# A four-layer graph network on one core: the last layer's own branch moved beside the gather, its end cut into node batches, and the SchNet end's exponentials gathered into one pass

## Chip, cores and metric

One core of a Trainium2 chip runs the whole network in one launch. The metric is device time in microseconds (us). TensorE (PE) multiplies matrices, VectorE (DVE) and ScalarE (ACT) do elementwise work, GpSimd (POOL) writes the descriptors of indirect gathers, SyncE (SP) starts plain DMAs.

## The reference, cut to what matters

3125 nodes with 64 features, 53125 edges sorted by destination. Four layers (GAT, SchNet, transformer, and a low/high/own mix), each followed by a residual sum and a layernorm. The change touches the end of the second and the whole of the fourth:

```python
# layer 2 (SchNet), after the sum over edges; ssp(x) = softplus(x) - log 2
out = ssp(agg @ Wc.T + bc) @ Wp.T + bp
x = _layernorm(x + out)
...
# layer 4
def _spmm(w, src, dst, h, n):
    return jax.ops.segment_sum(w[:, None] * h[src], dst, num_segments=n)
h_low = jax.nn.relu(_spmm(w_low, src, dst, x @ W_low, n))
h_high = jax.nn.relu(_spmm(w_high, src, dst, x @ W_high, n))
h_mlp = jax.nn.relu(x @ W_mlp)
feats = jnp.concatenate([h_low @ av_low, h_high @ av_high, h_mlp @ av_mlp], axis=1)
logits = jax.nn.sigmoid(feats) @ att_vec / 3.0
att = jax.nn.softmax(logits, axis=1)
out = 3.0 * (att[:, 0:1] * h_low + att[:, 1:2] * h_high + att[:, 2:3] * h_mlp)
x = _layernorm(x + out)
```

## The kernel before

Each engine's program is written out by hand and the engines meet at semaphores. A `Block` is a stretch in which every engine has its own program; at its end all engines meet. Nodes stand as 25 tiles of 128 rows; seven *node batches* are six times four tiles and one of a single tile (`batches`). Edges stand in tiles of 128 and are gathered in 55 groups of eight tiles (440 gathers of 128 rows each).

Layer 4 in four parts. `aggregate` (line 377): POOL gathers the source rows of the edges from a table in HBM (line 312) one behind the other, ACT scales each gathered tile by its two edge weights into `messages` (line 412, 16 instructions a group, two groups of buffers), DVE compares destinations with the lane number to get one-hot matrices (line 350), and PE adds one-hot times message into PSUM (line 375). PSUM's seven banks are opened and closed with zero matmuls (`frame_sums`, line 360). DVE then copies the sums out (`take_sums`, line 370). `dense` (lines 189, 201, 220, 233) turns the sums and the node rows and multiplies them by the three weights at once. A block of 34 DVE instructions over all nodes at once (lines 2201 to 2225) makes the three heads, their mix and the sum. `layernorm` (289 to 297) and `store` (152) follow. Each part is a Block of its own.

The SchNet end (the Block at line 1859 and on) runs over the seven node batches: PE turns the sums (1891), ACT copies them out (1946), PE multiplies by `Wc` (1901), ACT makes the softplus from `Abs`, `Exp` and `Ln` (1955, 1957, 1959), DVE joins it (`hidden`, 1988), PE turns the result (1912), ACT copies it (1967), PE multiplies by `Wp` (1919), DVE adds and centres (`centre`, 1996 to 2004). Its edge sums open and close with four zero matmuls of the same `frame_sums`.

The program code of the functions touched:

Of the kernel before, what the change touches and what calls it, by code (L numbers as in the profile page):

```python
# [56 lines left out]
def build(nc, a, out):  # L57

    with ExitStack() as ctx:
# [112 lines left out]
        def dense_programs(sources, weights, dest, take=None):  # L172
# [5 lines left out]
            xT = view(x_all, S * X1 - 2 * 3 * 512, 2, 3, 512)  # L178
# [198 lines left out]
        def aggregate(weight, table):  # L377
# [3 lines left out]
            acc = view(arena, 3584, KN, W)  # L381
# [5 lines left out]
            with nc.Block() as block:  # L387
                pool_gathers(block, table, gathered)

                @block.tensor  # L390
                def _(pe):
                    frame_sums(True)
# [8 lines left out]
                    frame_sums(False).then_inc(done, 1)  # L401

                @block.scalar
                def _(act):
                    for g in range(REAL):
# [8 lines left out]
                        last.then_inc(ready, 1)  # L414

                @block.vector
# [1436 lines left out]
        logs = view(x_all, 8000, 2, 256)  # L1853
        acc_T, u_T = view(x_all, 9000, 2, 512), view(x_all, 10100, 2, 512)
# [4 lines left out]
        with nc.Block() as block:  # L1859
# [24 lines left out]
            def _(pe):  # L1884
# [9 lines left out]
                def first_product(b):  # L1894
                    i, nj = batches[b]
                    pe.wait_ge(turned_sb.sem, turned_sb0 + b + 1)
                    if b >= 2:

                        pe.wait_ge(normed.sem, normed0 + b - 1)
                    for j in range(nj):  # L1900
                        last = nc.tensor.matmul(ps[:, 2 + b % 2, j * D:(j + 1) * D], acc_T[0:X1, b % 2, j * P:(j + 1) * P], Wc,
# [3 lines left out]
                def second_product(b):  # L1905
# [5 lines left out]
                    for j in range(nj):  # L1911
                        last = nc.tensor.transpose(ps[0:X1, 4 + b % 2, j * P:(j + 1) * P], u[:, i + j, :], ident[:, :])
# [11 lines left out]
                for b in range(len(batches)):  # L1924
# [3 lines left out]
                    if b:  # L1928
                        second_product(b - 1)
                second_product(LAST)  # L1930
# [8 lines left out]
            def _(act):  # L1939
# [8 lines left out]
                def softplus_of(b):  # L1948
                    i, nj = batches[b]
                    log = logs[:, b % 2, 0:nj * D]  # L1950
                    act.wait_ge(product.sem, product0 + b + 1)
                    if b >= 2:

                        act.wait_ge(normed.sem, normed0 + b - 1)
                    nc.scalar.activation(log, ps[:, 2 + b % 2, 0:nj * D], ACT.Abs).then_inc(softplus.sem, 1)
                    act.wait_ge(softplus.sem, softplus0 + b * 3 + 1)
                    nc.scalar.activation(log, log, ACT.Exp, scale=-1.0).then_inc(softplus.sem, 1)
                    act.wait_ge(softplus.sem, softplus0 + b * 3 + 2)
                    nc.scalar.activation(log, log, ACT.Ln, bias=half, scale=0.5).then_inc(softplus.sem, 1)

                def copy_hidden(b):
# [5 lines left out]
                    nc.scalar.copy(u_T[0:X1, b % 2, 0:nj * P], ps[0:X1, 4 + b % 2, 0:nj * P]).then_inc(turned_sb2.sem, 1)  # L1967
# [14 lines left out]
            def _(dve):  # L1982
                v = Vector(dve)

                def hidden(b):
                    i, nj = batches[b]
                    dve.wait_ge(softplus.sem, softplus0 + b * 3 + 3)
                    V.scalar_tensor_tensor(out=u[:, i:i + nj, 0:D], in0=ps[:, 2 + b % 2, 0:nj * D].rearrange("p (k d) -> p k d", d=D),
                                           scalar=0.0, in1=logs[:, b % 2, 0:nj * D].rearrange("p (k d) -> p k d", d=D),
# [200 lines left out]
        acc = aggregate(ew, table5)  # L2190
        h_all = view(x_all, 5 * KN * D, KN, 3 * D)
        hs = [h_all[:, :, n * D:(n + 1) * D] for n in range(3)]
        dense([acc, xw], [Wlh, Wm], h_all)
        feats = small[:, 0:3 * KN].rearrange("p (n k) -> p n k", n=3)
        logits = small[:, 3 * KN:6 * KN].rearrange("p (n k) -> p n k", n=3)
        extra = view(msg, 0, 2, KN)
        y = node[3]

        def steps(v, ask):
            for m in range(3):  # L2200
                v[V.tensor_scalar(hs[m], hs[m], 0.0, None, ALU.max)]
                v[V.tensor_tensor(node[4], hs[m], av[:, m:m + 1, :].to_broadcast([P, KN, D]), ALU.mult)]
                v[V.tensor_reduce(feats[:, m, :], node[4], AX, ALU.add)]
            ask()

            for j in range(3):
                v[V.tensor_scalar(logits[:, j, :], feats[:, 0, :], att[:, j:j + 1], None, ALU.mult)]
                for i in range(1, 3):
                    v[V.scalar_tensor_tensor(out=logits[:, j, :], in0=feats[:, i, :], scalar=att[:, 3 * i + j:3 * i + j + 1],
                                             in1=logits[:, j, :], op0=ALU.mult, op1=ALU.add)]  # L2210
            v[V.tensor_scalar(logits, logits, 1.0 / 3.0, None, ALU.mult)]
            top, tot = extra[:, 0, :], extra[:, 1, :]
            v[V.tensor_tensor(top, logits[:, 0, :], logits[:, 1, :], ALU.max)]
            v[V.tensor_tensor(top, top, logits[:, 2, :], ALU.max)]
            v[V.tensor_tensor(logits, logits, top.unsqueeze(1).to_broadcast([P, 3, KN]), ALU.subtract)]
            ask()
# [4 lines left out]
            v[V.tensor_tensor(logits, logits, tot.unsqueeze(1).to_broadcast([P, 3, KN]), ALU.mult)]  # L2221
            v[V.tensor_copy(y, xw)]
            for m in range(3):
# [58 lines left out]
```

## Time and profile before

| | |
|---|---|
| median of 3 runs | 4075.83 us (4068.1 to 4082.1) |
| the profiled execution | 4067.61 us |
| its span, first to last instruction | 4065.7 us |
| busy: PE, DVE, ACT, POOL | 58%, 49%, 44%, 62% of the span |
| mean granted TensorE clock | 0.624 of full speed |

A row of the timeline has start, duration, engine, line, operation, what it writes and reads, how many instructions were merged, and in brackets how long the engine sat idle before it and what ended that. PEld is the load of weights, which runs beside PE. A matmul in f32 shows as two rows.

### The profile page before, as it was taken

The numbers are of one execution on the slowest core, as the hardware profiler recorded it, in microseconds if no ns is written. First come the engines' busy times: TensorE is split into PE (matmuls) and PEld (weight loads), VectorE is DVE, ScalarE is ACT, GpSimd is POOL, SyncE is SP. The second block draws the span as 40 slices with busy tenths as digits, with TensorE's granted clock in tenths as the row PEclk, the third lists the DMA queues.
The fourth block names the chain that finished last, engine by engine and source line by source line (L and its number), as shares of the span: only waits on it lengthen the run. The fifth ranks groups of instructions, "written<-read, shape, count | busy, mean of one in ns | idle before, by whom it ended". The sixth has DMA issues, their size and how long they took to land. (4 is left out here: it accounts for less than half of the span.)

```text
span 4065.7 us, 49403 instructions
## 1 busy us (share of the span) xinstructions
PE 2372.4 (58%) x11270; PEld 1843.0 (45%) x11270; DVE 1997.4 (49%) x6251; ACT 1794.8 (44%) x4610; POOL 2537.6 (62%) x2653
## 2 busy tenths in 40 slices
PE   4477777211566748888864467775477774333344
PEld 2244444210455637666653355564355553333332
DVE  3488888511354636555535345565345564111115
ACT  1365554122453419988850045550045552333331
POOL 0777773067777417777726777746777754777760
PEclk8677777555555555555555578885577876565566
DMA  2454542132554312222202234332233331111110
GB/s 79 136 145 139 143 139 73 35 92 68 146 148 142 127 42 57 54 52 52 52 11 68 59 110 128 122 109 60 59 110 128 122 112 33 27 27 27 27 23 8
DMA packets 251827, 334.62 MB, mean 82 GB/s; under 512 B 90392, under 2 KB 145562, under 8 KB 251561
## 3 DMA queue, kind: packets, MB, share of 16 engines
q1 hardware_dynamic: 160040, 199.58, 15.0%
q0 software_dynamic: 91520, 131.96, 13.7%
q8 instruction: 111, 1.82, 0.2%
q14 instruction: 156, 1.27, 0.1%
HBM read 278.21 MB, written 53.08 MB: 81 GB/s over the span
## 5 line engine op out<-in xcount | busy, mean ns | idle before, releaser
L572 POOL DMA_INDIRECT x_all<-table,src_i x1760 | 1691.6, 961 | 930.8 <-issue 529.7
L312 POOL DMA_INDIRECT x_all<-table,src_i x880 | 841.0, 956 | 464.1 <-issue 267.6
L729 PE MATMUL ps<-x_all,arena 128*128 128x272 f32 (+1 forms) x1760 | 568.1, 484 | 208.2 <-DVE arena L1008 113.2
L729 PEld LDWEIGHTS ps<-x_all,arena 128*128 128x128 f32 x1760 | 403.9, 291 | 344.5 <-DVE x_all L972 161.3
L784 ACT ACTIVATE work<-x_all,score 128x65 f32<-128x65 f32 x1760 | 429.7, 335 | 235.8 <-PE ps L729 191.6
L350 DVE TENSOR_SCALAR arena<-lane,dsel 128x128 f32<-128x128 f32 x1320 | 283.9, 302 | 448.7 <-PE ps L375 445.6
L729 PE MATMUL ps<-work,arena 128*128 128x130 f32 x1760 | 347.1, 351 | 210.7 <-DVE x_all L1008 179.2
L658 PE MATMUL ps<-arena 128*128 x2640 | 365.5, 264 | 168.3 <-DVE x_all L854 112.7
L375 PE MATMUL ps<-arena 128*128 128x128 f32 x880 | 206.0, 428 | 343.6 <-ACT arena L412 343.6
L729 PEld LDWEIGHTS ps<-work,arena 128*128 128x128 f32 x1760 | 292.3, 240 | 249.2 <-DVE x_all L1008 211.1
L658 PEld LDWEIGHTS ps<-arena 128*128 128x128 bf16 x2640 | 267.0, 102 | 273.3 <-issue 194.1
L412 ACT ACTIVATE arena<-x_all,score 128x64 f32<-128x64 f32 x880 | 215.9, 333 | 345.6 <-DMA x_all<-table,src_i 345.6
L375 PEld LDWEIGHTS ps<-arena 128*128 128x128 f32 x880 | 191.0, 329 | 359.9 <-issue 359.9
L1008 DVE TENSOR_TENSOR arena<-arena,ps 128x272 f32 (+1 forms) x880 | 281.4, 326 | 108.5 <-PE ps L729 79.1
L854 DVE TENSOR_TENSOR x_all<-ps,x_all 128x520 f32<-128x520 f32 x220 | 143.6, 695 | 358.9 <-DMA x_all<-table,src_i 263.6
L1008 DVE TENSOR_TENSOR x_all<-x_all,ps 128x130 f32 x880 | 238.8, 288 | 103.7 <-PE ps L729 69.4
L375 PE MATMUL ps<-x_all,arena 128*128 128x65 f32 x880 | 201.9, 421 | 95.5 <-DVE x_all L1818 94.1
L801 ACT COPY work<-ps 128x256 f32<-128x256 f32 (+13 forms) x32 | 11.2, 349 | 531.8 <-PE ps L671 531.8
L375 PEld LDWEIGHTS ps<-x_all,arena 128*128 128x128 f32 x880 | 191.8, 330 | 105.5 <-issue 105.5
L754 ACT ACTIVATE arena<-arena,minus_lane 128x1024 bf16<-128x1024 bf16 x110 | 125.1, 1137 | 217.6 <-DMA arena<-dst_in_block 217.6
L654 PE MATMUL ps<-arena 128*128 x880 | 113.1, 184 | 168.6 <-DVE x_all L848 132.1
L847 DVE TENSOR_REDUCE work<-ps 128x64 f32<-128x192 f32 (+1 forms) x110 | 29.4, 267 | 349.3 <-DMA x_all<-table,src_i 309.1
(320 smaller groups left out, 3341.8 us busy)
## 6 DMA issues: line engine op xcount, KB each, us to landing
arena<-onehots SPq DMA_DIRECT2D x110, 512.0 KB
x_all<-table,src_i POOLq DMA_INDIRECT x2640, 2.5
arena<-dst_in_block SPq DMA_DIRECT2D x110, 256.0 KB, 3.7
onehots<-arena SPq DMA_DIRECT2D x55, 512.0 KB, 2.7
arena<-onehots_turned SPq DMA_DIRECT2D x110, 256.0 KB
onehots_turned<-arena SPq DMA_DIRECT2D x55, 256.0 KB, 3.3
arena<-ea_in SPq DMA_DIRECT2D x440, 32.0 KB
score<-flags SPq DMA_DIRECT2D x104, 32.0 KB
```

The lines of the kernel that those rows point to most:

```text
L312: pool.indirect_dma_start(out=xa[:, n, 0:D], out_offset=None, in_=table, in_offset=bass.IndirectOffsetOnAxis(ap=src_i[:, n:n + 1], axis=0) ...
L350: last = V.tensor_scalar(onehots_of[:, j, :], lane[:, :], dsel[:, n0 + j:n0 + j + 1], None, ALU.is_equal)
L375: return nc.tensor.matmul(at[:, bass.ds(place, row.shape[1])], onehot, row, start=False, stop=False)
L412: last = nc.scalar.activation(messages[:, g % 2 * G + j, h * D:(h + 1) * D], xa[:, g * G + j, 0:D], ACT.Copy, scale=weight[:, g * G + j, h ...
L572: pool.indirect_dma_start(out=xr[:, n % (held * G), 0:width], out_offset=None, in_=table, in_offset=bass.IndirectOffsetOnAxis(ap=src_i[:, ...
L654: last = nc.tensor.matmul(ps[:, g % 2, j * 3 * H:(j + 1) * 3 * H], ohT[:, g % SLOTS, j * P:(j + 1) * P], node_rows, start=True, stop=True)
L658: last = nc.tensor.matmul(ps[:, j // 2, (j % 2) * 256:(j % 2) * 256 + F], ohT[:, g % SLOTS, j * P:(j + 1) * P], node_rows[:, k * F:(k + 1) ...
L729: nc.tensor.matmul(ps[:, STEP_BANK + n % BANKS, 0:W], oh[:, s % 2, j * P:(j + 1) * P], row, start=True, stop=True).then_inc(done, 1)
L754: nc.scalar.activation(ohT[:, g % SLOTS, :], ohT[:, g % SLOTS, :], ACT.Abs, bias=minus_lane[:, :]).then_inc(measured, 1)
L784: last = nc.scalar.activation(messages[:, s % 2, j, h * X1:(h + 1) * X1], xr[:, n % (held * G), :], ACT.Copy, scale=sc[:, n, h:h + 1])
L854: last = V.tensor_tensor(prod.rearrange("p (b j) (h x) -> p b j h x", j=2, h=H)[:, :, j], ps[:, 0:4, j * 256:j * 256 + F].rearrange("p b ( ...
L1008: V.tensor_tensor(at, at, ps[:, STEP_BANK + n % BANKS, 0:W], ALU.add).then_inc(summed, 1)
```

## The change

What it does, in its parts:

- `frame_sums` multiplies zeros in bf16 (one pass) instead of f32; it serves the SchNet layer (four matmuls at the start, four at the end) and layer 4 (seven and seven).
- The own branch of layer 4 (node rows times `W_mlp`, relu, its head) is made inside the gather's Block: PE, ACT and DVE run it ahead of their loops over the groups.
- Behind the loops, in the same Block, the end of layer 4 runs over the seven node batches: DVE copies the sums out by bank; PE turns a batch (`turn`) and multiplies it by the two weights; ACT copies and applies relu; DVE makes the two heads. After sigmoid, mix and softmax, ACT scales low and own parts, DVE scales the high part, adds, and normalises batch by batch; SP stores each batch.
- The SchNet end makes `Abs` and `Exp` of all batches first, then `Ln` of each followed by the second product. Its first products get four banks of PSUM, its second turns share banks 0 and 1.

```diff
             for n in range(4 if narrow else -(-KN // 4)):
-                last = nc.tensor.matmul(ps[:, n, :], zeros, xs[0:1, 0:8, 0:D], start=start, stop=not start)
+                nothing = zeros.bitcast(BF16)
+                last = nc.tensor.matmul(ps[:, n, :], nothing[:, 0:P], nothing[:, 0:256].unsqueeze(1).to_broadcast([1, 2, 256]), start=start, stop=not start)
...
                 @block.tensor
                 def _(pe):
+                    first[0](pe)
+                    pe.wait_ge(taken.sem, first_taken)
                     frame_sums(True)
...
                     frame_sums(False).then_inc(done, 1)
+                    ending[0](pe)
...
                 @block.scalar
                 def _(act):
+                    first[1](act)
...
                 @block.vector
                 def _(dve):
+                    first[2](dve)
+                    own_feature(dve)
...
                     dve.wait_ge(done, REAL + 1)
-                    take_sums(acc)
-            return acc
+                    ending[2](dve)
...
                 copy_sums(0)
                 for b in range(len(batches)):
                     if b < LAST:
                         copy_sums(b + 1)
-                    softplus_of(b)
+                    exponential(b)
+                for b in range(len(batches)):
+                    nc.scalar.activation(log_of(b), log_of(b), ACT.Ln, bias=half, scale=0.5).then_inc(softplus.sem, 1)
                     if b:
                         copy_hidden(b - 1)
                 copy_hidden(LAST)
...
+        def own_feature(dve):
+            v = Vector(dve)
+            dve.wait_ge(taken.sem, first[3])
+            v[V.tensor_scalar(h_own, h_own, 0.0, None, ALU.max)]
+            v[V.tensor_tensor(own_scaled, h_own, av[:, 2:3, :].to_broadcast([P, KN, D]), ALU.mult)]
+            v[V.tensor_reduce(feats[:, 2, :], own_scaled, AX, ALU.add)]
...
+            turn(0)
+            for b, (i, nj) in enumerate(batches):
+                if b < LAST:
+                    turn(b + 1)
+                pe.wait_ge(turned_sb.sem, turned_sb0 + b + 1)
...
+                    last = nc.tensor.matmul(ps[:, 1 + b % 2, j * P:(j + 1) * P], rows_T[:, b % 2, j * P:(j + 1) * P], Wlh[:, 0:2 * D],
+                                            start=True, stop=True)
...
+            act.wait_ge(to_act.sem, to_act0 + 3)
+            for b, (i, nj) in enumerate(batches):
+                for k in range(i, i + nj):
+                    nc.scalar.activation(h_own[:, k, :], h_own[:, k, :], ACT.Copy, scale=logits[:, 2, k:k + 1])
+                    last = nc.scalar.activation(h_pair[:, k, 0:D], h_pair[:, k, 0:D], ACT.Copy, scale=logits[:, 0, k:k + 1])
+                last.then_inc(low_taken.sem, 1)
+                if b:
+                    root(b - 1)
...
+            for b, (i, nj) in enumerate(batches):
+                at = slice(i, i + nj)
+                high = h_pair[:, at, D:2 * D]
+                v[V.tensor_tensor(high, high, logits[:, 1, at].unsqueeze(2).to_broadcast([P, nj, D]), ALU.mult)]
+                v[V.tensor_tensor(y[:, at, :], xw[:, at, :], high, ALU.add)]
+                dve.wait_ge(low_taken.sem, b + 1)
+                v[V.tensor_tensor(y[:, at, :], y[:, at, :], h_pair[:, at, 0:D], ALU.add)]
+                v[V.tensor_tensor(y[:, at, :], y[:, at, :], h_own[:, at, :], ALU.add)]
+                v[V.tensor_reduce(mean[:, at], y[:, at, :], AX, ALU.add)]
+                v[V.tensor_scalar(mean[:, at], mean[:, at], 1.0 / D, None, ALU.mult)]
+                v[V.tensor_tensor(y[:, at, :], y[:, at, :], bc(mean[:, at].unsqueeze(2), nj, D), ALU.subtract)]
+                v[V.tensor_tensor(squares[:, at, :], y[:, at, :], y[:, at, :], ALU.mult)]
+                v[V.tensor_reduce(var[:, at], squares[:, at, :], AX, ALU.add)]
+                V.tensor_scalar(var[:, at], var[:, at], 1.0 / D, EPS, ALU.mult, ALU.add).then_inc(last_out.sem, 1)
+                if b:
+                    end_scale(dve, v, b - 1)
+            end_scale(dve, v, LAST)
```

ACT in the SchNet end. Before, the second and third batch: L1955 is `Abs`, L1957 `Exp`, L1959 `Ln`, L1946 and L1967 are copies out of PSUM.

```order
L1946 COPY x_all<-ps 65x512
L1955 ACTIVATE x_all<-ps 128x256
L1957 ACT_TABLE_LOAD
L1957 ACTIVATE x_all<-x_all 128x256
L1959 ACT_TABLE_LOAD
L1959 ACTIVATE x_all<-x_all,wbuf 128x256
L1967 COPY x_all<-ps 65x512
```

Each batch loads a table twice. Now, from the first batch on (L1965 `Abs`, L1967 `Exp`, L1957 the first copy):

```order
L1957 COPY x_all<-ps 65x512 x2
L1965 ACTIVATE x_all<-ps 128x256
L1967 ACT_TABLE_LOAD
L1967 ACTIVATE x_all<-x_all 128x256
L1957 COPY x_all<-ps 65x512
L1965 ACTIVATE x_all<-ps 128x256
L1967 ACTIVATE x_all<-x_all 128x256
```

The second batch has no load. The place where the second pass begins (L1984 `Ln`, L1976 the second copy):

```order
L1965 ACTIVATE x_all<-ps 128x64
L1967 ACTIVATE x_all<-x_all 128x64
L1984 ACT_TABLE_LOAD
L1984 ACTIVATE x_all<-x_all,wbuf 128x256 x2
L1976 COPY x_all<-ps 65x512
L1984 ACTIVATE x_all<-x_all,wbuf 128x256
L1976 COPY x_all<-ps 65x512
```

Fourteen table loads became two, and every `Ln` with its copy moved behind the last `Exp`.

PE at the start of the gather's Block. Before, the zero matmuls stood first (L360), then the first group (L339 reads its places, L375 adds):

```order
L390 UNCONDITIONAL_BRANCH
L360 MATMUL ps<-xs,zeros 128x512 x7
L339 TENSOR_LOAD step_i
L375 ISA
L375 MATMUL ps<-arena 128x128
```

Now the own branch stands ahead of them (L189 turns, L201 multiplies); its last rows:

```order
L189 MATMUL ps<-ident,xs 64x128 x4
L201 MATMUL ps<-wbuf,work 128x64 x4
L189 MATMUL ps<-ident,xs 64x128 x4
L201 MATMUL ps<-wbuf,work 128x64 x4
L189 MATMUL ps<-ident,xs 64x128
L201 MATMUL ps<-wbuf,work 128x64 x5
L361 MATMUL ps<-zeros 128x512 x7
L339 TENSOR_LOAD step_i
```

25 turns and 25 products came in ahead of the first group.

DVE behind the loop. Before, the sums are copied out (L370), a Block ends, and `dense` copies its products (L233):

```order
L350 TENSOR_SCALAR arena<-lane,dsel 128x128 x440
L370 COPY arena<-ps 128x512 x6
L370 COPY arena<-ps 128x128
L387 UNCONDITIONAL_BRANCH
L168 UNCONDITIONAL_BRANCH
L233 COPY x_all<-ps 128x384 x12
L233 COPY x_all<-ps 128x192
```

The copies of `dense` are gone from DVE. Now, from the loop on: L2287 copies the sums, L2291 and L2293 make the heads of a batch, and after the mix each batch is ten instructions (L2317 to L2327) and two of scaling (L2336, L2337):

```order
L350 TENSOR_SCALAR arena<-lane,dsel 128x128 x440
L2287 COPY arena<-ps 128x512 x6
L2287 COPY arena<-ps 128x128
L2291 TENSOR_TENSOR x_all<-x_all,score 128x512
L2293 TENSOR_REDUCE small<-x_all 128x4x2
```

The Block no longer ends between the two. Then a later batch, the second or a following one:

```order
L2317 TENSOR_TENSOR x_all<-x_all,small 128x4x64
L2318 TENSOR_TENSOR x_all<-xs,x_all 128x256
L2320 TENSOR_TENSOR x_all<-x_all 128x256
L2321 TENSOR_TENSOR x_all<-x_all,arena 128x256
L2322 TENSOR_REDUCE work<-x_all 128x4
L2323 TENSOR_SCALAR work<-work 128x4
L2324 TENSOR_TENSOR x_all<-x_all,work 128x256
L2325 TENSOR_TENSOR x_all<-x_all 128x256
L2326 TENSOR_REDUCE work<-x_all 128x4
L2327 TENSOR_SCALAR work<-work 128x4
L2336 RECIPROCAL work<-work 128x4
L2337 TENSOR_TENSOR xs<-x_all,work 128x4x64
```

Instructions over all 25 tiles (128x1600) became pieces of four tiles (128x256).

## Rows read from the trace of the kernel before

**Rows 1.** The page's first line.

```profile
span 4065.7 us, 49403 instructions
```

**Rows 2.** Timeline, last group of the gather and the closing of the sums.

```profile
3952.66 3.93 ACT L412 ACTIVATE arena<-x_all,score 128x64 f32<-128x64 f32 x16 [7.20 <-DMA x_all<-table,src_i]
...
3956.84 3.77 PE L375 MATMUL ps<-arena 128*128 128x128 f32 x16 [7.35 <-ACT arena L412]
...
3960.54 8.94 PE L360 MATMUL ps<-xs,zeros 1*128 1x512 f32 x14
...
3969.52 3.88 DVE L370 COPY arena<-ps 128x512 f32<-128x512 f32 x7 [28.13 <-PE ps L360]
```

**Rows 3.** Timeline, sigmoid, first step of the final sum, last step of the layernorm, store.

```profile
4029.68 0.27 ACT L2226 ACTIVATE small<-small 128x75 f32<-128x75 f32 x1 [13.14 <-DVEq L254]
...
4035.07 1.82 DVE L2222 COPY x_all<-xs 128x1600 f32<-128x1600 f32 x1
...
4057.10 1.83 DVE L297 TENSOR_TENSOR xs<-x_all,small 128x1600 f32<-128x1600 f32 x1
4059.41 3.06 SPq L152 DMA_DIRECT2D out<-xs  x2
```

**Rows 4.** Windows: length, busy time of PE, PEld, DVE, ACT, POOL, granted clock, DMA.

```profile
3960.50:3964.10 3.60, 3.60 (x9) 1.64 (x9) 0.00 (x0) 0.00 (x0) 0.00 (x0) 0.97 0.00 0
3964.10:3969.50 5.40, 5.38 (x7) 1.66 (x5) 0.00 (x0) 0.00 (x0) 0.00 (x0) 0.50 0.00 0
...
3981.50:4003.10 21.60, 20.87 (x97) 12.77 (x96) 4.09 (x8) 4.24 (x8) 0.00 (x0) 1.00 0.00 1
...
1480.00:1495.00 15.00, 13.87 (x64) 12.70 (x63) 2.93 (x12) 2.58 (x5) 0.00 (x0) 0.50 0.00 0
```

**Rows 5.** Timeline, start of the loop; the gathers of line 312: min/median/max ns.

```profile
3398.72 12.28 PE L360 MATMUL ps<-xs,zeros 1*128 1x512 f32 x14 [9.18 <-PEq L330]
...
3430.69 3.93 ACT L412 ACTIVATE arena<-x_all,score 128x64 f32<-128x64 f32 x16 [6.29 <-DMA x_all<-table,src_i]
...
L312 POOL DMA_INDIRECT x_all<-table,src_i x880: 940/944/1082, 1503.2 to 3949.1; - x176
```

**Rows 6.** Timeline in layer 3: a gather beside a DVE instruction that reads two SBUF tensors.

```profile
2182.55 3.54 DVE L278 TENSOR_TENSOR arena<-arena 128x3250 f32<-128x3250 f32 x1
2183.40 3.51 POOL L572 DMA_INDIRECT x_all<-table,src_i  x1 [0.30 <-issue]
```

**Rows 7.** Timeline of PE in layer 3: bf16 matmuls of 130 columns, clock 0.50.

```profile
2236.91 3.33 PE L658 MATMUL ps<-arena 128*128 x24 [1.60 <-DVE x_all L854]
```

**Rows 8.** Layer 3's end on DVE: one node batch's first and the next one's first; a group.

```profile
3390.13 0.41 DVE L2119 TENSOR_TENSOR x_all<-arena,ps 128x256 f32<-128x256 f32 x1
...
3393.23 0.21 DVE L2119 TENSOR_TENSOR x_all<-arena,ps 128x64 f32<-128x64 f32 x1
...
L2123 DVE TENSOR_TENSOR x_all<-x_all,small 128x256 f32<-128x256 f32 x6 | 2.5, 424 | 0.2
```

**Rows 9.** SchNet end: closing, first turns, one batch's second half, last product; loads before `Exp`.

```profile
2068.89 7.19 PE L360 MATMUL ps<-xs,zeros 1*128 1x512 f32 x8
...
2078.43 1.94 PE L1891 MATMUL ps<-ident,arena 128*65 128x128 f32 x8 [2.36 <-PEq L1690]
...
2121.28 1.06 PE L1912 MATMUL ps<-ident,x_all 128*65 128x128 f32 x4
...
2125.36 0.56 ACT L1967 COPY x_all<-ps 65x512 f32<-65x512 f32 x1
...
2125.97 1.97 PE L1919 MATMUL ps<-wbuf,x_all 65*128 65x64 f32 x8 [3.64 <-ACT x_all L1967]
...
2134.91 0.69 PE L1919 MATMUL ps<-wbuf,x_all 65*128 65x64 f32 x2 [0.35 <-ACT x_all L1967]
...
L1957 ACT ACT_TABLE_LOAD x7 | 9.0, 1283 | 0.1
```

**Rows 10.** SchNet start: PE's first product of edge features.

```profile
1511.24 2.08 PE L1762 MATMUL ps<-arena,wbuf 128*128 128x512 f32 x2 [1.44 <-DMA arena<-ea_in]
```

More of the change, by code:

```diff
@@ L375, in add_step, with aggregate @@
             return nc.tensor.matmul(at[:, bass.ds(place, row.shape[1])], onehot, row, start=False, stop=False)
-        def aggregate(weight, table):
+        def aggregate(weight, table, first, own_feature, ending):
             W = 2 * D
-            acc = view(arena, 3584, KN, W)
+            first_taken = first[3]
             at = 3584 + KN * W
@@ L1972, in _ @@
                         copy_sums(b + 1)
-                    softplus_of(b)
+                    exponential(b)
+                for b in range(len(batches)):
+                    nc.scalar.activation(log_of(b), log_of(b), ACT.Ln, bias=half, scale=0.5).then_inc(softplus.sem, 1)
                     if b:
@@ L2189, in build @@
             recycle()
[L2190 to L2193, printed above, removed]
+        h_own, own_scaled = view(arena, 0, KN, D), view(arena, 1600, KN, D)
+        sums_at = view(arena, 3584, KN, 2 * D)
+        h_pair, y, squares = view(x_all, 0, KN, 2 * D), view(x_all, 4000, KN, D), view(x_all, 6000, KN, D)
+        rows_T, weighed = view(x_all, 8000, 2, 512), view(x_all, 10000, KN, 2 * D)
@@ L2194, in build @@
         feats = small[:, 0:3 * KN].rearrange("p (n k) -> p n k", n=3)
         logits = small[:, 3 * KN:6 * KN].rearrange("p (n k) -> p n k", n=3)
[L2196 to L2204, printed above, removed]
+        tensor, scalar, vector = dense_programs([xw], [Wm[:, 2 * D:3 * D]], h_own, turned_rows=view(work, 0, 2, 3, 512))
@@ new lines, in build @@
+        first = (tensor, scalar, vector, taken.base)
+        mean, var, std, inv = (work[:, k * KN:(k + 1) * KN] for k in range(4))
+        top, tot = work[:, 4 * KN:5 * KN], work[:, 5 * KN:6 * KN]
+        low_taken, last_out = Signal(sem("low_scaled")), Signal(sem("rows_out"))
+        logits_ready = Signal(sem("logits_ready"))
+        normed0, turned0, turned_sb0, product0, taken0, to_act0, from_act0, finished0 = (
+            signal.base for signal in (normed, turned, turned_sb, product, taken, to_act, from_act, finished))
@@ L2206, in steps @@
             for j in range(3):
                 v[V.tensor_scalar(logits[:, j, :], feats[:, 0, :], att[:, j:j + 1], None, ALU.mult)]
[L2208 to L2209 removed]
+                for n in range(1, 3):
+                    v[V.scalar_tensor_tensor(out=logits[:, j, :], in0=feats[:, n, :], scalar=att[:, 3 * n + j:3 * n + j + 1],
                                              in1=logits[:, j, :], op0=ALU.mult, op1=ALU.add)]
@@ L2228, in build @@
-        layernorm(y, node[4], xw)
-        full = N // P
-        store([(out[0:full * P, :].rearrange("(k p) d -> p k d", p=P), xs[:, 0:full, 0:D]),
-               (out[full * P:N, :], xs[0:N - full * P, full, 0:D])])
+            V.tensor_tensor(logits, logits, tot.unsqueeze(1).to_broadcast([P, 3, KN]), ALU.mult).then_inc(to_act.sem, 1)
+            dve.wait_ge(to_act.sem, to_act0 + 3)
+            for b, (i, nj) in enumerate(batches):
+                at = slice(i, i + nj)
+                high = h_pair[:, at, D:2 * D]
[12 more added lines that the diff above has]
+                    end_scale(dve, v, b - 1)
@@ L2234 @@
+        aggregate(ew, table5, first, own_feature, (end_tensor, end_scalar, end_vector, end_sync))
 def kernel(**inputs):
```

127 lines of the change are left out of this document (93 added, 34 removed).

## The prediction

> **What bounds the kernel now.** I read the page's span first [rows 1], then the timeline of the last layer, then that of the SchNet end, because the change touches only these two places and the start of a gather; the rest of the 4065.7 us is common to both kernels. In the last layer the gather sets the pace up to the last group: ACT waits 7.20 us for the rows of that group, PE then adds it, and from 3960.54 on nothing is gathered any more [rows 2]. What follows is a tail in which one engine works while the others wait. PE closes the sums for 8.94 us, DVE copies them from 3969.52 on [rows 2], then `dense` and the heads run until sigmoid starts at 4029.68, mix and softmax until 4035.07, final sum and layernorm until 4057.10 + 1.83 = 4058.93, store and program end until 4065.7 [rows 1, 3]. So the tail is 105 us, all of it on the path. The SchNet end is such a stretch too: from 2078.43 to 2134.91 + 0.69 = 2135.60, 57.2 us [rows 9], in which each batch's two table loads of 1.283 us stand between its two products.
>
> **SchNet, the closing.** Four f32 zero matmuls took 7.19 us [rows 9]. No row has a bf16 matmul of 512 columns. From above: 24 bf16 matmuls of 130 columns took 3.33 us [rows 7], 0.139 each, which scaled by 512/130 gives 0.55. From below: a quarter of the f32 row, 7.19/4/4 = 0.45. I take 0.5 at this clock, 2.0 for four: 5.2 less (5.0 to 5.4). The same four at the layer's start save nothing: PE waits there for edge features from DMA anyway, 1.44 us [rows 10], and those come no earlier; if that wait were gone the price would be the same 5 us.
>
> **SchNet, the two passes.** In the first pass PE has 25 turns at 1.06/4 and 25 products at 1.97/4 [rows 9]: 6.6 + 12.3 = 18.9, less some 0.2 of overlap at a handover, 17.5. ACT has per batch a copy of 0.56 and two activations of half the width, at most 0.56 each: 1.7 against PE's 2.9, so PE sets the pace and even the one load for `Exp` is hidden. An odd batch's product waits for `Abs` of the batch in front of it, because the two share a bank; behind it on PE stand the later turns. `Abs` follows that product directly while PE turns four tiles (1.06), so it costs next to nothing. Then comes what nothing hides: the last `Exp` (0.5), the load for `Ln` (1.28), the first `Ln` (0.5) and DVE's `hidden` (0.42, as a 256-wide row [rows 8]): 3.0 in all, 20.5 so far. In the second pass a batch goes turn 1.06, copy 0.56, product 1.97, with overlap and handovers 3.4; six times, and the last tile 0.4 + 0.3 + 0.7: 22. DVE's `centre` and next `hidden` (seven rows of some 0.45 at most, under 3.0) fit into 3.4. The block's PE ends after 42.3 instead of 57.2: 15 less. Without any overlap (3.6 a batch, 19 in the first pass) it is 12 less, with a period of 3.2 it is 17.
>
> The page ScalarE: Activation LUTs of the Trainium skill (What ACT_TABLE_LOAD costs) gives a switch of set about 2.66 us, the load and a drain behind it; rows have 1.283 with `Exp` following at once, so by the page the twelve loads that go would be 32 us, by the row 15.4. The same page (Table sets) knows a set with both `exp` and `ln`, with which there would be nothing to gain; the seven loads in the row say that this program does not use it.
>
> **Last layer, the start.** Own turns and products are 75 rows of PE. The nearest row, the same program for 65 features, shows 64 in 15 us at clock 0.50 [rows 4]: 17.6. With the zeros (7 x 0.5) PE is free at 3398.72 + 21 = 3420. DVE has then three instructions over 1600 elements, at most 1.83 each [rows 3], and the first one-hots: the first group is added at about 3424 to 3428, some 9 us late. ACT needs the third group's rows only at 3430.69 [rows 5], for which the first group must be done; the second follows while ACT scales. With 4 us of work in 10 the loop has caught up by then: cost nothing. What it can cost is POOL's pace, since POOL never pauses. A gather beside a DVE instruction with two SBUF tensors took 3.51 instead of 0.94: 2.6 lost of 3.54 [rows 5, 6]. `own_feature` has one of 1.83. I take 1.5, from 0 (no gather starts in it) to 5 (all three instructions hold POOL).
>
> The page VectorE: DVE Perf Modes of the Trainium skill (Two Vector instructions with no wait between them) says that the second SBUF read interface, which two-tensor instructions and one-source ones in a two-port mode use, is shared with GpSimd; by that the relu would hold POOL as well, and the cost would be up to 2.9 instead of 1.5.
>
> **Last layer, the tail.** Closing: seven zeros. Before, the clock was 0.97 in the first 3.6 us and 0.50 after [rows 4]. At the upper level 7 x 0.25 = 1.75, at the lower 3.5; I take 2.5: 6.4 less (5.4 to 7.2).
>
> From there to sigmoid it was 4029.68 - 3969.48 = 60.2. Now: two of DVE's copies (0.6 apart, 3.88 for seven), as turns of the first two batches need these banks, 1.4; then PE. At clock 0.50 a batch is a turn 1.06 and four products at 3.77/8 [rows 2, 9]: 2.95, or 18.4 for 25 tiles. At the upper level half. There DVE's heads would bind about as much: a product and a reduce of 512, each 0.424 + 256 x 1.05 ns = 0.69 (the slope from 256 to 1600 elements [rows 3, 8]), 1.45 a batch. `dense` ran at 1.00 with PE busy 20.87 of 21.60 [rows 4], and this PE is as busy, so I let it rise after the first two batches: 13.5. Then the last relu and either DVE's last head or the load for sigmoid, 2.0, and 1 for handovers: 18 (16.5 to 22.5), so 42.2 less.
>
> Sigmoid, mix, softmax: 5.4, unchanged; the load for `Exp` lies beside DVE's mix as before.
>
> Final sum: before 4058.93 - 4035.07 = 23.9. Layer 3 has the same normalisation by batch: 3.10 from one batch to the next [rows 8]. Now come three more instructions of 0.424 + 0.03: 4.47, six times 26.8. The first batch waits for ACT's eight scalings (0.245 apart, 3.93 for 16 [rows 2]; 2.2 with the start, of which DVE fills 0.9): 1.3. ACT is ahead later, 2.2 against 4.47. The single tile and the last scaling are 2.5. Together 30.6: 6.7 more (5.5 to 8.5).
>
> Store: six of seven batches leave under cover, the last is 53 rows. Before 6.8 from DVE's end to the span's end, 3.06 of it the transfer [rows 3]; I take 5.6: 1.2 less (0 to 2).
>
> **The sum.** -5.2 - 15 + 1.5 - 6.4 - 42.2 + 6.7 - 1.2 = -61.8. On the profiled execution's 4067.61 that is 4005.8; the median of the runs lies 8.2 higher, and from it the prediction is 4014.0. All bounds on the good side give -70, all on the bad side -47.
>
> **The rivals.**
>
> *The clock stays low through the tail.* For: the SchNet-like program with 65 features stayed at 0.50 although PE was busy 13.87 of 15 [rows 4], and the closing with zeros fell back to 0.50. Against: `dense` with 128 features rose. Price: 4.5 in the products and 1 in the closing, 4019.5. Chance 0.12.
>
> *The SchNet passes bring nothing*, if turns, copies and products of the second pass queue up as before (each batch still goes through three engines in turn). Then 15 is lost: 4029. Against: the loads stand in the row, and nothing takes their place. Chance 0.05.
>
> *The late start is carried to the end*, if the groups never catch up: 9 us, 4023. Against: 4 of 10 us of work. Chance 0.04.
>
> *Slower.* The one place where little per instruction is much in all is POOL: 440 gathers. The longest took 1.082 instead of 0.944 [rows 5]. If the one-hots, which now start late and in another phase, met every gather, 440 x 0.138 = 61 would eat the whole gain; it decides from 0.14 each. At 0.18 each the time is 4093. Against: the loop's DVE stream is the same, its one-hots cover a sixth of a group, and the median of 880 is 0.944. Chance 0.04, half of it within 0.3%.
>
> **How the numbers follow.** My forecast has 0.75 and the time 4014. Its range 4003 to 4026 is widened for the spread of the three runs, 7 us to either side, and for the low clock and the SchNet case: 4000 to 4030 leaves out less than 2 in 10. What this measurement can tell from no change is 0.3%, 12 us. Faster 0.96, within it 0.02, slower 0.02.
>
> **What would show it.** Right: SchNet closing near 2 us and its block's PE near 42; gathers on POOL back to back with at most one or two long ones near the start; closing of the last layer 2 to 3.5; sigmoid some 18 us behind it; ten DVE rows in 4.5 us per batch. Wrong: DVE waiting for ACT's scalings in every batch, ACT loading a table between scaling and root, PE at 0.50 with DVE waiting for relu, or a gather spacing above 1.25.

## The result and the profile after

The changed kernel took 4011.23 us (median of 4 runs, 4008.27 to 4013.56) against 4078.97 for the kernel before on the same chip (4 runs, 4068.1 to 4086.64): a ratio of 0.9835, 95% interval 0.9811 to 0.986, or 67.7 us. The forecast was 4014.0, with 61.8 us gained. Two later groups of runs gave 66.6 and 66.5 us, so the gain is 5 to 6 us larger than the sum said. That the time is only 2.8 us off is partly luck: the kernel before ran 3.1 us slower here than the 4075.83 from which the forecast was worked out. The profiled execution, at 4013.56 us against 4067.61, gained only 54.1; most of the difference lies in parts that both kernels share, as the second trace of the changed kernel shows below.

The page's first line, as in [rows 1]:

```profile
span 4011.7 us, 49461 instructions
```

The end of the gather loop in the timeline (start, duration, instruction, count, wait in front of it and what ended it), which answers [rows 2]:

```profile
3946.54 3.93 ACT L421 ACTIVATE arena<-x_all,score 128x64 f32<-128x64 f32 x16 [7.45 <-DMA x_all<-table,src_i]
...
3950.72 3.77 PE L376 MATMUL ps<-arena 128*128 128x128 f32 x16 [7.61 <-ACT arena L421]
...
3954.43 3.16 PE L361 MATMUL ps<-zeros 1*128 1x512 bf16 x7
```

The last group still waits for its rows, then ACT, then PE, as before. The closing takes 3.16 instead of 8.94: 5.8 less. It ends at 3957.59. Its granted clock was 0.50 throughout, where before it was 0.97 in the first 3.6 us [rows 4].

Sigmoid, the end of the mix, the first sum that waits for ACT, ACT's table load ahead of its first root, the last scaling and the last two stores, which answer [rows 3]:

```profile
3972.60 0.27 ACT L2271 ACTIVATE small<-small 128x75 f32<-128x75 f32 x1 [0.85 <-DVE small L2293]
...
3977.66 0.24 DVE L2311 TENSOR_TENSOR small<-small,work 128x75 f32<-128x75 f32 x1
...
3980.06 0.43 DVE L2320 TENSOR_TENSOR x_all<-x_all 128x256 f32<-128x256 f32 x1 [1.24 <-ACT x_all L2278]
...
3981.87 1.28 ACT L2262 ACT_TABLE_LOAD   x1
...
4008.51 0.37 SPq L2345 DMA_DIRECT2D out<-xs  x1
4008.59 0.23 DVE L2337 TENSOR_TENSOR xs<-x_all,work 128x64 f32<-128x64 f32 x1
4008.93 0.36 SPq L2348 DMA_DIRECT2D out<-xs  x1
```

From the closing's end to sigmoid it is now 15.0 us instead of 60.2. From sigmoid to the weights it is 5.3, as before. The final sum runs from 3977.90 to 4008.82, 30.9 instead of 23.9; its first batch waits 1.24 for ACT's scalings and later ones don't. The table load between scaling and root, which the prediction names as a sign of being wrong, comes once, and DVE does not wait for it. From DVE's end to the span's end it is 2.9 instead of 6.8. The windows of that stretch, before and now (columns as in [rows 4], DMA share last but one):

```profile
4058.93:4065.70 6.77, 0.00 (x0) 0.00 (x0) 0.00 (x0) 0.00 (x0) 0.00 (x0) 0.50 0.54 118
...
4008.82:4011.70 2.88, 0.00 (x0) 0.00 (x0) 0.00 (x0) 0.00 (x0) 0.00 (x0) 0.50 0.24 50
```

Length times share gives 3.7 us of DMA work before and 0.7 now.

The windows of the pipeline (length; busy time of PE, PEld, DVE, ACT, POOL; granted clock; DMA), which answer [rows 4]:

```profile
3959.00:3961.00 2.00, 2.00 (x9) 1.78 (x10) 2.00 (x4) 0.61 (x2) 0.00 (x0) 0.50 0.00 0
3961.00:3964.00 3.00, 3.00 (x16) 3.00 (x17) 1.00 (x3) 1.44 (x3) 0.00 (x0) 0.55 0.04 8
3964.00:3970.00 6.00, 5.98 (x53) 5.76 (x52) 5.45 (x9) 4.59 (x10) 0.00 (x0) 1.00 0.00 0
```

PE works at the lower level (1.2 GHz) for 4.7 us and then at the upper one (2.4 GHz); DVE is nearly as full there, 5.45 of 6.

The start of the loop, PE, DVE and POOL in one timeline, which answers [rows 5, 6]:

```profile
3407.77 0.66 PE L201 MATMUL ps<-wbuf,work 64*128 64x64 f32 x2 [0.67 <-DVE arena L233]
...
3408.50 1.33 POOL L312 DMA_INDIRECT x_all<-table,src_i  x1 [0.30 <-issue]
3408.72 0.99 DVE L2220 TENSOR_SCALAR arena<-arena 128x1600 f32<-128x1600 f32 x1
3408.74 3.16 PE L361 MATMUL ps<-zeros 1*128 1x512 bf16 x7 [0.32 <-DVE arena L233]
3409.75 1.83 DVE L2221 TENSOR_TENSOR arena<-arena,score 128x1600 f32<-128x1600 f32 x1
3410.14 2.25 POOL L312 DMA_INDIRECT x_all<-table,src_i  x1 [0.30 <-issue]
3411.61 1.82 DVE L2222 TENSOR_REDUCE small<-arena 128x25 f32<-128x1600 f32 x1
3412.69 0.94 POOL L312 DMA_INDIRECT x_all<-table,src_i  x1 [0.30 <-issue]
...
3415.26 6.56 PE L376 MATMUL ps<-arena 128*128 128x128 f32 x32 [3.36 <-DVE arena L350]
...
3427.03 3.78 PE L376 MATMUL ps<-arena 128*128 128x128 f32 x16 [5.20 <-ACT arena L421]
```

The own branch fills PE until 3408.43. The first two groups are added together, at 3415.26, and the third waits for ACT again, so the loop has caught up with POOL. POOL pays: one gather is 0.39 longer and the next 1.31. The reduce lengthens none.

The SchNet end, which answers [rows 9]:

```profile
2078.16 1.88 PE L361 MATMUL ps<-zeros 1*128 1x512 bf16 x4
...
2082.40 1.94 PE L1902 MATMUL ps<-ident,arena 128*65 128x128 f32 x8 [2.36 <-PEq L1701]
...
2086.57 1.28 ACT L1967 ACT_TABLE_LOAD   x1
...
2099.99 1.28 ACT L1984 ACT_TABLE_LOAD   x1
...
2102.37 1.11 PE L1924 MATMUL ps<-ident,x_all 128*65 128x128 f32 x4 [3.39 <-DVE x_all L2000]
...
2124.15 0.69 PE L1931 MATMUL ps<-wbuf,x_all 65*128 65x64 f32 x2 [0.35 <-ACT x_all L1976]
```

The closing went from 7.19 to 1.88. The block's PE ends after 42.4 instead of 57.2. PE has one long wait, 3.39, between the passes: for the last `Exp`, the load for `Ln`, the first `Ln` and DVE. In the second pass it waits 0.67 in each batch for ACT's copy.

### The profile page after: what moved, and what is told of

Same layout as the page of the kernel before. It is cut to its first block and busy times, and to the rows that moved or that the text cites. A ratio compares the mean times of both kernels' runs of the same rounds, so it can differ in the third digit from the quotient of the medians.

```text
span 4011.7 us, 49461 instructions
## 1 busy us (share of the span) xinstructions
PE 2346.5 (58%) x11248; PEld 1839.7 (46%) x11248; DVE 1997.0 (50%) x6328; ACT 1798.8 (45%) x4661; POOL 2549.7 (64%) x2653
```

## The experiments

All kernels compute the reference in full. The runs came in three groups, each on one chip with the kernel before beside it. The changed kernel ran in the first and the third; the second group's runs are compared with it only by way of the kernel before. The theory: the gain is a sum of separate stretches, each with its own mechanism. The main rivals: one of the parts brings nothing, or its gain is another part's.

**The changed kernel again** (no edit; first and third group).

> The changed kernel once more, beside the kernel before on the same chip, as the ground for the runs of this group. Theory (the gain is a sum of separate terms in the tail of the last layer and in the SchNet end, and nothing in the common parts moved): 60 to 68 us faster than before in the runs' medians, and in the profile the same marks as in the first one: SchNet closing 1.9, its block's PE 42.4, sigmoid 15.0 behind the closing, DVE 30.9 for the final sum. Rival (the first comparison was partly luck of the common parts, the gathers of the two loops above all): under 55 or over 75, with the same marks.

> The changed kernel a third time, as the ground for the two runs beside it. Theory: 62 to 72 us faster than before; final sum on DVE 30.9, two long gathers of 1.3 and 2.25 at the loop's start, 551 to 553 from first to last gather.

Measured: 4000.06 against 4066.69 (ratio 0.984, 0.9827 to 0.9854), 66.6 us; and 4004.85 against 4071.34 (0.9834, 0.982 to 0.9847), 66.5 us. In the first of them the marks are SchNet closing 1.88, its block 42.4, sigmoid 14.5 behind the closing, final sum 30.9. Its last loop has its first gather at 3380.60 instead of 3389.75, with the same program ahead of it. So 9 us of the weak first profile are scatter ahead of the last loop, and the gain itself repeats.

**SchNet's end as before.** Per batch `Abs`, `Exp` and `Ln` in a row; the order of the products on PE and the banks of PSUM went back with it (ACT's part is shown), the rest of the program is the changed one:

```diff
-                    exponential(b)
-                for b in range(len(batches)):
-                    nc.scalar.activation(log_of(b), log_of(b), ACT.Ln, bias=half, scale=0.5).then_inc(softplus.sem, 1)
+                    softplus_of(b)
                     if b:
                         copy_hidden(b - 1)
```

> The SchNet end as before (one softplus per batch, Abs, Exp and Ln after one another, two loads a batch), all else as changed. Theory (the loads were on the path and two passes take them away): 14 to 16 us slower than the changed kernel, the block's PE from first turn to last product 57 instead of 42.4, the tail of the last layer as in the changed kernel. Rival (the two passes bring nothing, each batch goes through three engines in turn anyway): within 3 us of the changed kernel.

Measured: 4016.52 (4 runs, 4012.57 to 4018.45), 16.5 us slower than the changed kernel in its group, just above the 14 to 16 expected. In its timeline, the block's first turns, a second product and the last product:

```profile
2074.73 1.94 PE L1902 MATMUL ps<-ident,arena 128*65 128x128 f32 x8 [2.36 <-PEq L1701]
...
2122.26 1.97 PE L1930 MATMUL ps<-wbuf,x_all 65*128 65x64 f32 x8 [3.63 <-ACT x_all L1978]
...
2131.20 0.69 PE L1930 MATMUL ps<-wbuf,x_all 65*128 65x64 f32 x2 [0.35 <-ACT x_all L1978]
```

57.2 again, 14.7 more, and PE waits 3.63 for ACT ahead of a batch's second product; the second load and most of the first lie in that wait. The rival falls: the two passes bring what was forecast. That the loads alone are the price is argued, since order and banks came back together with them. A batch took 8.91 in this trace, and ACT stood idle for 3.9 of it, so an order that lets the loads lie beside PE's work might have won much of this too; it was not tried.

**Zeros in f32.**

```diff
-                nothing = zeros.bitcast(BF16)
-                last = nc.tensor.matmul(ps[:, n, :], nothing[:, 0:P], nothing[:, 0:256].unsqueeze(1).to_broadcast([1, 2, 256]), start=start, stop=not start)
+                last = nc.tensor.matmul(ps[:, n, :], zeros, xs[0:1, 0:8, 0:D], start=start, stop=not start)
```

> Only the zero matmuls back in f32, in both places where sums are opened and closed. Theory: SchNet closing 7.2 instead of 1.9 (5.3 more), last closing 3.6 at the upper level to 12.6 at the lower one (7 x 1.80, the SchNet row) instead of 3.2; before it was 8.9, because the clock was 0.97 in its first half. Openings hidden, in both loops. In all 6 to 15 us slower than the changed kernel, 11 if the clock goes as before. Rival (the type doesn't set the time of a matmul with one row of weights, the closing got shorter for another reason, such as the operand read by itself): closings of 1.9 and 3.2, no difference.

Measured: 4010.92 (4009.03 to 4013.12), 10.9 us slower. The two closings in its timeline:

```profile
2065.91 7.19 PE L360 MATMUL ps<-xs,zeros 1*128 1x512 f32 x8
...
3944.49 8.94 PE L360 MATMUL ps<-xs,zeros 1*128 1x512 f32 x14
```

5.3 and 5.8 more, 11.1 in all. The edit brings back the type and, with it, the operand read (`xs`), which were not tried apart; two rows for each matmul instead of one speak for the type. The loop's opening took 12.31 instead of 3.16 and cost nothing: its fourth group was added 47.23 us behind the first gather, and 47.31 in the changed kernel.

**The own branch behind the gather.** Its programs on PE, ACT and DVE moved behind the copies of the sums:

```diff
-                    first[0](pe)
-                    pe.wait_ge(taken.sem, first_taken)
                     frame_sums(True)
...
                     frame_sums(False).then_inc(done, 1)
+                    pe.wait_ge(normed.sem, ending[4])
+                    first[0](pe)
+                    pe.wait_ge(taken.sem, first_taken)
                     ending[0](pe)
```

> The own branch (turns, products, copies and the three instructions of the own feature) moved from the start of the gather to behind its end, between the copies of the sums and the pipeline. Theory (beside the gather it is hidden but for 1.7 us of POOL; behind it nothing covers it): PE's own rows take 10 us at the upper level to 19 at the lower one, and 2.5 more since they wait for all seven copies of the sums instead of two; the own feature's 4.6 us on DVE lie beside the first turns but for 1 to 2: 13 to 22 us slower than the changed kernel, less 1.7 in the gather, so 12 to 20; sigmoid 29 to 38 behind the closing. Rival 1 (the branch was as well hidden behind the gather, the gain is the pipeline's alone): within 4 us. Rival 2 (the late start was carried through the loop): with the branch gone from the start the loop from first to last gather is 8 or more us shorter, and little is lost.

Measured: 4022.09 (4018.84 to 4023.17), 22.0 us slower, more than the 12 to 20 that I gave it. In its timeline the closing, the branch's first turns, the own feature and sigmoid:

```profile
3938.39 1.88 PE L361 MATMUL ps<-zeros 1*128 1x512 bf16 x7
...
3944.24 1.92 PE L189 MATMUL ps<-ident,xs 128*64 128x128 f32 x8 [3.97 <-DVE arena L2286]
...
3963.83 0.99 DVE L2219 TENSOR_SCALAR arena<-arena 128x1600 f32<-128x1600 f32 x1
...
3977.94 0.27 ACT L2270 ACTIVATE small<-small 128x75 f32<-128x75 f32 x1 [0.85 <-DVE small L2294]
```

Sigmoid stands 37.7 behind the closing instead of 14.5: the branch needs 19.3 on PE, as long as beside the gather. First to last gather is 549.8 instead of 551.2, so 1.4 comes back there, and the closing is 1.3 shorter (granted clock 0.88 in it instead of 0.50; why is not known). That is 20.5 of the 22.0. Both rivals fall: the branch was on the path, and its late start in the changed kernel is not carried through the loop. Windows of the same trace show PE at its lower level through the branch and at the upper one late in the pipeline (columns as above):

```profile
3950.00:3956.00 6.00, 6.00 (x27) 4.85 (x27) 0.98 (x4) 1.16 (x2) 0.00 (x0) 0.50 0.00 0
...
3970.00:3975.00 5.00, 5.00 (x46) 4.97 (x45) 4.24 (x7) 3.97 (x8) 0.00 (x0) 1.00 0.00 0
```

**Heads behind all products** (second and third group). The overlap inside the pipeline taken away:

```diff
-                dve.wait_ge(taken.sem, taken0 + b + 1)
+                dve.wait_ge(taken.sem, taken0 + len(batches))
```

> Only the overlap inside the pipeline taken away: DVE starts the heads of the first batch when ACT has taken the last batch's product, all else as changed. Theory (from the second batch on DVE's heads bind, 1.33 a batch, and PE and ACT lie beside them): heads from 0.3 behind the last relu, six times 1.33 and 0.6, so sigmoid 21 to 22 behind the closing instead of 14.5 to 15.0, 6 to 7.5 us slower than the changed kernel. Rival (PE binds at its lower level and DVE only follows it): heads at 1.33 each would still need 8.6, but PE's last product would come no earlier, so 8.6 slower; or, if the handovers of DVE and ACT in between are what binds, less than 4.

> The run with the heads behind all products once more, since its trace showed 6.4 us more from closing to sigmoid (20.9 instead of 14.5) and its runs, on another chip than those of the changed kernel, only some 2. Theory (nothing gives the 6.4 us back, the small difference was the scatter between chips and executions): 4 to 8 us slower than the changed kernel in this group. Rival (something behind sigmoid takes it back): under 3 us.

Measured: 4002.81 (against 4067.3 of before; ratio 0.9842, 0.9829 to 0.9856), and in the third group 4011.43 (4004.77 to 4013.56) against 4004.85 of the changed kernel, 6.6 slower. In the first of them:

```profile
3937.86 3.16 PE L361 MATMUL ps<-zeros 1*128 1x512 bf16 x7
...
3953.36 0.69 DVE L2291 TENSOR_TENSOR x_all<-x_all,score 128x512 f32<-128x512 f32 x1 [8.42 <-ACT x_all L2269]
...
3961.92 0.27 ACT L2271 ACTIVATE small<-small 128x75 f32<-128x75 f32 x1 [7.29 <-DVE small L2293]
```

Sigmoid 20.9 behind the closing (21.3 in the other), 6.4 more: the heads, 8.5 us on DVE, are hidden but for the last two. In the second group the runs' gain is only 2 us below the changed kernel's, in the third the runs are 6.6 slower but their ranges overlap, so the traces carry this reading and the runs alone don't.

**The own feature behind the last one-hots.**

```diff
                     first[2](dve)
-                    own_feature(dve)
                     for g in range(REAL):
...
+                    own_feature(dve)
                     dve.wait_ge(done, REAL + 1)
```

> The own feature's three DVE instructions moved from the start of the gather to behind its last one-hots, where DVE idles for 22 us before the closing. Theory (the product of two SBUF tensors and, in part, the relu hold POOL, which never pauses in the loop; nothing else is lost by the early place): the two long gathers (1.33 and 2.25) go back to 0.95, the stretch from first to last gather is 549.5 to 550 instead of 551.2 to 553, the tail unchanged, 1 to 2 us faster than the changed kernel, too little for the runs' medians to show. Rival (the gathers near the start are long because the first messages and one-hots start then, not because of the own feature): the same two long gathers stay, or others take their place at the new spot.

Measured: 3997.93 (3996.08 to 4000.51; ratio to before 0.9828, 0.9815 to 0.9842), no difference from the changed kernel that the groups can tell. First to last gather is 550.8, not the 549.5 to 550 expected. The rival's second half was right: the long gathers came along to the new place.

```profile
3918.43 1.00 DVE L2220 TENSOR_SCALAR arena<-arena 128x1600 f32<-128x1600 f32 x1
3918.85 1.39 POOL L312 DMA_INDIRECT x_all<-table,src_i  x1 [0.30 <-issue]
3919.47 1.82 DVE L2221 TENSOR_TENSOR arena<-arena,score 128x1600 f32<-128x1600 f32 x1
3920.54 1.57 POOL L312 DMA_INDIRECT x_all<-table,src_i  x1 [0.30 <-issue]
```

I had overlooked that POOL still gathers when DVE is done with its one-hots; the last gather is at 3927.41. The run does settle what lengthens them: these DVE instructions, wherever they stand, and not the start of the loop.

**The end in larger batches.** Five of 4, 8, 8, 4 and 1 tiles for scaling, normalisation and store; then the same with the own feature late:

```diff
+        parts = [(0, 4), (4, 8), (12, 8), (20, 4), (24, 1)]
...
-            for b, (i, nj) in enumerate(batches):
+            for b, (i, nj) in enumerate(parts):
                 at = slice(i, i + nj)
                 high = h_pair[:, at, D:2 * D]
```

> The final sum, normalisation and store in five batches of 4, 8, 8, 4 and 1 tiles instead of six of 4 and one of 1; heads and products as changed. Theory (each DVE instruction has a part that doesn't grow with its length, 0.424 for 256 elements against 1.83 for 1600 gives 0.155, and 0.035 of handover; twelve instructions a batch): two batches fewer are 4.4 us less, the final sum 26.5 instead of 30.9, in all 4 to 5 us faster than the changed kernel. Rival (larger batches wait for ACT's scalings, or for the longer store behind them): a wait in front of line 2322 of 1 or more in the second and third batch, gain under 1.5.

> Both at once: own feature behind the loop and the end in batches of 4, 8, 8, 4 and 1. Theory: the two don't meet, so 1.7 and 4.4 add up to 6 us less than the changed kernel, 73 less than before in runs on one chip. Rival (the own feature at its new place delays the copies of the sums, or the larger batches' wait eats their gain): under 3.

Measured: 3994.74 (ratio to before 0.982, 0.9806 to 0.9833) and 3992.12 (0.982, 0.9806 to 0.9833), 72.6 and 75.2 us faster than before. The final sum takes 26.8 in both traces, 4.1 less than 30.9, and no batch but the first waits for ACT. In the second of them the own feature lengthens two gathers at its new place again, the first by 0.86 beside the relu alone:

```profile
3911.05 1.80 POOL L312 DMA_INDIRECT x_all<-table,src_i  x1 [0.30 <-issue]
3911.75 0.98 DVE L2222 TENSOR_SCALAR arena<-arena 128x1600 f32<-128x1600 f32 x1
3912.76 1.83 DVE L2223 TENSOR_TENSOR arena<-arena,score 128x1600 f32<-128x1600 f32 x1
3913.15 2.25 POOL L312 DMA_INDIRECT x_all<-table,src_i  x1 [0.30 <-issue]
```

So the 2.6 us between the two kernels aren't the gather's. Only the larger batches are shown to bring something, 4.1 in the traces; by the runs the ratios' intervals still overlap with the changed kernel's.

**Twelve tiles, and the own feature behind the last gather.** The feature waits for the next to last group's addition, and the batches are 4, 8, 12 and 1:

```diff
+                    dve.wait_ge(done, REAL - 1)
+                    own_feature(dve)
                     dve.wait_ge(done, REAL + 1)
...
+        parts = [(0, 4), (4, 8), (12, 12), (24, 1)]
```

> The own feature behind the next to last group's addition, when POOL has issued its last gather and DVE still idles for some 14 us before the closing; and the end in batches of 4, 8, 12 and 1 tiles. Theory: no gather over 1.15, first to last gather 549.5 to 550.3 instead of 551 to 553; final sum 24.7 instead of 30.9 (2.06 for each batch fewer, as the run with five batches showed); nothing else moves: 8 us faster than the changed kernel, 70 to 80 than before. Rivals: the store of twelve tiles, issued 0.8 us before the last one, is late and the end comes 1 us or more further behind DVE than 2.9; or the own feature delays the copies of the sums, whose first row then waits for DVE and not for PE.

Measured: 3996.43 (3994.02 to 3999.12; ratio to before 0.9813, 0.98 to 0.9826), 8.4 us faster than the changed kernel beside it and 74.9 than before. The last rows of its timeline:

```profile
3986.72 0.96 DVE L2340 TENSOR_TENSOR xs<-x_all,work 128x768 f32<-128x768 f32 x1
...
3987.79 0.22 DVE L2340 TENSOR_TENSOR xs<-x_all,work 128x64 f32<-128x64 f32 x1
3988.13 0.62 SPq L2351 DMA_DIRECT2D out<-xs  x1
```

The final sum is 24.7, as expected. The first rival is right too: the span ends 4.2 behind DVE instead of 2.9, so 1.3 of the 2.06 that the next batch fewer saves goes to the larger store, and the groups can't tell this version from the one with five batches. The second rival is not seen: the copies of the sums still wait for PE's closing. The one long gather at either end of the loop is the last (1.30, where none over 1.15 was expected), and it is 562.1 from the first gather to the closing instead of the 563.7 of the changed kernel beside it. Final sum, store and this are 6.5 of the 8.4 us; the rest is within the scatter of the runs.

## Why the prediction was right, and where it was off

The mechanisms held, but for a detail of the store. For sizes I use the changed kernel's second trace, in which the stretch from first gather to closing and the one to sigmoid are among the shortest of all; its terms sum to 67.0, beside 65.7 between the spans of the two traces and 66.6 between the medians (predicted in brackets): SchNet closing -5.3 (-5.2), two passes -14.7 (-15), first gather to closing +1.4 (+1.5), last closing -5.8 (-6.4), closing to sigmoid -45.7 (-42.2), final sum +7.0 (+6.7), store -3.9 (-1.2): -67.0 (-61.8). Two terms lie outside the bounds that were given for them: closing to sigmoid, by 3.5 from its forecast, and the store, by 2.7. Both were off to the same side, and together they are more than the whole difference of 5.2.

**SchNet.** The zero matmuls are 0.47 each, near the lower bound of 0.45. The first pass and the hole between the passes took 20.0 (20.5), the second pass has a period of 3.49 (3.4). Two small sums of the working don't come out: the hole's parts add to 2.7 and not 3.0 (PE waited 3.39), and a period of 3.2 would give 16 less and not 17. Putting the old end back cost 14.7 in the trace: 1.23 for each of the twelve loads that the change removes, near their 1.283 [rows 9].

The page ScalarE: Activation LUTs of the Trainium skill (What ACT_TABLE_LOAD costs) would have made these twelve an estimated 32 us; no trace here shows the drain behind a load (in the changed kernel the load at 2099.99 ends at 2101.27, and `Ln` starts at 2101.28), and the run with the old end, with its 14.7, disagrees with the page.

**The start.** Hidden, but for POOL; the branch took 19.3 of PE (17.6). The POOL term of 1.5 was about right: the product of two tensors holds a gather by 1.31, the relu by 0.39 (0.86 where it stood late), the reduce by nothing. All traces of unmoved features have 551.2 to 553.0 from first to last gather, against 549.8 without the branch and in the kernel before. So the start cost 1.4 to 3.2, of which the two long gathers are 1.7 each time; the rest is spread over the loop and differs between traces of one kernel.

The page VectorE: DVE Perf Modes of the Trainium skill (Two Vector instructions with no wait between them) says that two-tensor instructions, and one-source ones in a two-port mode, read through an interface that is shared with GpSimd. If the relu runs in such a mode, it should hold POOL as well; the prediction put that at up to 2.9, and the trace shows 1.7 (2.2 where the feature stood late): it agrees that the relu holds POOL, for 0.39 of its 0.99 at the start of the loop and for 0.86 of 0.98 at the late place.

**Last closing.** It ran at 0.50 from end to end, so the 2.5 taken between the two levels should have been the lower one's, put at 3.5; it took 3.16.

**Closing to sigmoid: the term that was mis-sized,** by 3.0 to 3.5 us (18 against 15.0 and 14.5). The step that failed is "I let it rise after the first two batches: 13.5". The number doesn't follow from its own figures: eight tiles at 2.95 a batch and 17 at half of it are 12.2, so 1.3 of the miss is arithmetic. The clock rose 3.6 to 4.7 us after PE's first turn in all traces without the branch in front, not after the 5.9 of two batches, and a batch then took 1.33 from relu to relu, since turns and products overlap (0.60 + 1.06, less 0.33), not 1.48. PE's part was 10.5 in the second trace and 11.0 in the first. DVE's heads at 1.33 bind equally. Of the 45.7, the run with the branch behind puts 23.2 on the branch and the one with the heads behind 6.4 on hiding the heads; if the two add up, some 16 are left that no run takes apart; narrower products, fewer ends of Blocks and fewer copies are candidates.

**Store.** "I take 5.6" was too cautious, and "3.06 of it the transfer" misreads [rows 3]: that row merges two instructions with which SP starts DMAs. The transfer itself is in the windows above, 3.7 us of DMA work behind DVE's end before and 0.7 now, 3.0 less; the rest of the 3.9 is in what lies around it. Nor do six of seven batches leave under cover: the sixth is issued at 4008.51, 0.3 ahead of DVE's end.

**Rivals.** In the three traces of the changed kernel the clock stayed low for 4.7 us of the pipeline at most, not through it. The late start was gone by the third group: the first was added 25.5 us behind the first gather instead of 15.3, the third 37.2 to 37.3 instead of 35.6, and that much POOL had lost. The slower case, every gather at 1.08, is excluded by the loop's length, 1.4 to 3.2 us more in all.

## What to carry to other kernels

In this kernel work behind the last gather cost its whole length, and the same work beside a loop that another engine paces only what it took from that engine: here some 1.7 us for some 22. Cut a serial end into batches so that engines overlap, but cut each stage by its own limit: the products and heads ran beside one another in batches of four, while the DVE-bound final sum paid 2.06 us for every batch more. Before moving work into an engine's idle time, look at which other engine is still running then: DVE was idle, but POOL was not done.

## What the runs showed of the hardware

TensorE's clock stayed low while PE was full. In the run with the branch behind the gather, PE did turns and products of the own branch (64 features) from 3944.24 on and was busy for 6.00 of 6.00 us in the window shown, at a granted clock of 0.50 (1.2 GHz). The clock rose to 1.00 (2.4 GHz) only in the pipeline behind it, on 128 features, some 6 us after its first turn. Beside the gather the same branch ran at 0.50 too, with PE busy for 18.2 of 19.2 us. Why was not tried.

Of three DVE instructions over 1600 elements in SBUF, a product of two tensors held a gather by up to 1.31 us, a relu by 0.36 to 0.86, a reduce never; the amounts changed with how the gather lay to them (1.33 and 2.25 at one place, 1.39 and 1.57 at another, 1.80 and 2.25 at a third). One thing is alike in all traces: a held gather ended either 0.12 us behind the end of the relu or 0.81 to 0.82 us behind the end of the instruction that held it. For the rows of the loop's start that is 3408.72 + 0.99 + 0.12 = 3409.83 and 3409.75 + 1.83 + 0.81 = 3412.39. The gather of [rows 6] also ended 0.82 behind its DVE instruction, so that row already told when a held gather ends.
